# A cross-attention and FFN layer on one core: a new form of the FFN on TensorE, one PSUM bank for queries, scores in row tiles, and new orders on every engine

## The chip, the cores and the metric

The kernel runs on one core of a Trainium2 chip. The metric is the device time of one execution in microseconds; runs of the kernel before and after are compared on the same chip. The engines are called TensorE (PE in the profile, PEld for its weight loads), VectorE (DVE), ScalarE (ACT), GpSimd (POOL) and SyncE (SP, which here only issues DMAs).

## What is computed

Four batches of 2048 tokens of width 512 pass a cross-attention over 77 context tokens and then a factored FFN, each with a layer norm in front and a residual behind:

```python
x = x + xattn(layernorm(x), ctx, ctx, mask, Wq, Wk, Wv, Wo)   # 16 heads of 32, softmax over 77 keys
x = x + ffn(layernorm(x), Win, bin_, W1, b1, W2, b2, Wout, bout)

def ffn(x, ...):                                  # M = 64, INNER = 16
    s = einsum('btd,dm->btm', x, Win) + bin_      # 64 numbers a token
    h = relu(s[..., None] * W1 + b1)              # 64 x 16 numbers a token
    g = einsum('btmh,mh->btm', h, W2) + b2        # back to 64
    return einsum('btm,md->btd', g, Wout) + bout
```

Inputs and output are float32. The kernel keeps precision by splitting an operand into a high and a low fp16 part and adding three products (high-high, high-low, low-high): "three passes".

## The kernel before

The 8192 tokens are 16 groups of 512 (four tiles of 128). The program is a software pipeline of 20 steps, numbered -2 to 17. In step i five groups are in work: group i+2 is loaded, normalised and transposed (AHEAD: `x_statistics`, `x_normal`, `x_part`, `x_low`, `turn_x`), group i+1 gets its queries (FRONT: `q`, `q_part`, `q_low`), group i its softmax (SOFT), group i-1 the second half of its attention and its second norm (BACK), group i-2 its FFN (FFN). Steps -2 to 0 are `fill_step`, 1 to 13 `loop_step` (2 to 13 in a hardware loop of four steps a turn), 14 to 17 `drain_step`. Every engine has its own order of calls written out in these three functions; the engines run through them strictly in that order and meet at semaphores.

Softmax goes by halves: `logits(step, k)`, k = 0 to 7, makes the scores of one tile and eight heads in two PSUM banks; `maxima` (VectorE, L1287 and L1291) takes the row maxima and subtracts them, `exps` (ScalarE, L949), `sums` (VectorE, L1301), `divide` (GpSimd, L726), `p_part` (ScalarE, L957, the high part), `p_low` (GpSimd, L732, the low part), `turn_p` (SP, L479, a DMA transpose), and then `pv` (TensorE, L1661) for a pair of tiles. Calls with k from -4 to -1 belong to the last four halves of the group before. `a_part` and `a_low` split the result, `wo` (TensorE, L1606 into `mm_banks`) multiplies it, `residual` adds it to x and takes statistics (L1320, L1323), `h_means` gives mean and variance (L1332 to L1335), `back_rstd` (GpSimd, L685, L689) the scale and shift, `h_normal` and `h_part` (ScalarE, L929, L939) and `h_low` (GpSimd, L699) the normalised parts, `turn_h` (SP, L464) their transpose. `add_bout` (GpSimd, L709) adds the last bias ahead of time.

The FFN before: `ffn_in` (L1690) makes s for 512 tokens, the high and the low half of Win in two column tiles of 64, so that s stands in two 64-partition halves of one bank. `s_part` (ScalarE, L967) and `s_low` (VectorE, L1342, L1345) turn it into `s_parts`, high parts on 64 partitions and low parts on the other 64. `ffn_pre` (L1698) spreads eight elements of s over 128 partitions (16 inner units each) by a matmul with the 0/1 matrix `spread`, once for each of eight chunks, into the two `tr_banks`, which the queries use too; `relus` (ScalarE, L977) writes a chunk to `inner`, which has four slots. `ffn_g` (L1707) multiplies four chunks at a time with `w2_blocks`, fp32, in four column tiles of 32. `g_copy` and `g_low` split g, `ffn_out` (L1717) multiplies it in two passes (high and low part of g side by side on 128 partitions), `output` (VectorE, L1357) adds it.

PSUM: two `tr_banks` and two `mm_banks`, each pair a ring whose order of use is a written list (`TR_ORDER`, `MM_ORDER`); four `lg_banks` for scores. A matmul waits until the bank's last reader is done.

Of the kernel before, what the change touches and what calls it, by code (L numbers as in the profile page):

```python
# [39 lines left out]
P = 128  # L40
D = 512
# [16 lines left out]
MJ = M // J  # L58
# [4 lines left out]
IN_SLOTS = 4  # L63
# [11 lines left out]
TR_SETUP = [("ctxT", c) for c in range(C)] + [("inner", 0), ("inner", 1)] + [(w, c) for w in ("wkT", "wqT") for c in range(C)]  # L75
TR_ORDER = {
    FILL: (
        (LATE, "wvT", 0), (LATE, "wvT", 1), (LATE, "wvT", 2), (LATE, "wvT", 3), (LATE, "woT", 0), (LATE, "woT", 1),
        (LATE, "woT", 2), (LATE, "woT", 3), (FRONT, "q", 0), (FRONT, "q", 1), (FRONT, "q", 2), (FRONT, "q", 3),
    ),  # L80
    LOOP: (
        (FFN, "pre", 4), (FFN, "pre", 5), (FFN, "pre", 6), (FFN, "pre", 7), (FRONT, "q", 0), (FRONT, "q", 1),
        (FRONT, "q", 2), (FRONT, "q", 3), (BACK, "pre", 0), (BACK, "pre", 1), (BACK, "pre", 2), (BACK, "pre", 3),
    ),
    DRAIN: (
        (FFN, "pre", 4), (FFN, "pre", 5), (FFN, "pre", 6), (FFN, "pre", 7), (FRONT, "q", 0), (FRONT, "q", 1),
        (FRONT, "q", 2), (FRONT, "q", 3), (BACK, "pre", 0), (BACK, "pre", 1), (BACK, "pre", 2), (BACK, "pre", 3),
    ),
}
# [3 lines left out]
        (LATE, "v", 0), (LATE, "v", 1), (LATE, "v", 2), (LATE, "v", 3), (SOFT, "pv", 0), (SOFT, "pv", 1),  # L93
# [3 lines left out]
        (FFN, "g", 0), (FFN, "out", 0), (FFN, "out", 1), (FFN, "out", 2), (FFN, "out", 3), (BACK, "pv", 2),  # L97
        (BACK, "pv", 3), (BACK, "wo", 2), (BACK, "wo", 3), (SOFT, "pv", 0), (SOFT, "pv", 1), (SOFT, "wo", 0),
        (SOFT, "wo", 1), (BACK, "s", 0),
    ),  # L100
    DRAIN: (
        (FFN, "g", 0), (BACK, "pv", 2), (BACK, "pv", 3), (FFN, "out", 0), (BACK, "wo", 2), (BACK, "wo", 3),
        (SOFT, "pv", 0), (SOFT, "pv", 1), (SOFT, "wo", 0), (SOFT, "wo", 1), (FFN, "out", 1), (BACK, "s", 0),
        (FFN, "out", 2), (FFN, "out", 3),
# [49 lines left out]

def cuts():


    for n in range(PB):
        for h in range(2 * HC):
            first, last = max(KEYS * h, P * n), min(KEYS * (h + 1), P * (n + 1))  # L160
            if first < last:
                yield n, h, first - KEYS * h, first - P * n, last - first
# [1740 lines left out]
```

## Time and profile before

| | us |
|---|---|
| median of 3 runs (909.92 to 912.0) | 910.9 |
| the profiled execution | 910.64 |
| its span in the trace | 908.9 |
| TensorE busy | 774.3 (85%) |
| VectorE busy | 631.5 (69%) |
| GpSimd busy | 622.0 (68%) |
| ScalarE busy | 536.7 (59%) |
| mean granted TensorE clock, of full speed | 0.929 |

Busy times are unions of the instructions' spans. The trace gives each instruction's start and duration, and for idle time ahead of it what released it. Matmuls overlap: each of a row of 512-column passes lasts longer than the distance to the next, so work is counted by distances. The chain of waits follows the end of the program back, at each step to what released it.

### The profile page before, as it was taken

Reading aid. Unit: us, or ns where it says so; the run is one execution under the profiler, and the core shown is the slowest. Engines: PE = TensorE matmul, PEld = TensorE weight load, DVE = VectorE, ACT = ScalarE, POOL = GpSimd, SP = SyncE. Lnnn points to the kernel's source line nnn. Section 1 sums busy time; section 2 is a strip of 40 time slices with the busy share of each in tenths; the row PEclk is TensorE's granted clock in tenths of the full one; section 3 lists DMA queues with packets and bytes.
Section 4 is the critical chain, followed back from the end, with each engine's and each line's share of the span. In section 5 each row is a group of like instructions: output and inputs, shape, how many; then the busy total and the mean of one; then the engine's idle time right before and its main releaser. Section 6 shows DMA issues by size and latency. Waiting matters only on the chain.

```text
span 908.9 us, 16991 instructions
## 1 busy us (share of the span) xinstructions
PE 774.3 (85%) x5714; PEld 375.4 (41%) x5714; DVE 631.5 (69%) x1134; ACT 536.7 (59%) x833; POOL 622.0 (68%) x627
## 2 busy tenths in 40 slices
PE   5856789898989897998989896989989898988646
PEld 4423344353535343443535352544435353534121
DVE  2236668686868787687878686786878686878422
ACT  2345356757584857567574847566675757565513
POOL 7026486869586977669695868768696969686820
PEclk9979979899989999899999898998999899999978
DMA  8524474786769594876778685768668585645621
GB/s 323 145 48 81 92 125 86 128 176 115 169 119 187 105 186 84 154 168 128 151 118 172 135 182 78 167 131 155 148 129 175 106 174 106 104 117 93 142 49 76
DMA packets 329175, 121.03 MB, mean 133 GB/s; under 512 B 316783, under 2 KB 317447, under 8 KB 329083
## 3 DMA queue, kind: packets, MB, share of 16 engines
q1 hardware_dynamic: 328507, 119.22, 64.6%
q8 instruction: 50, 0.82, 0.4%
q10 hardware_dynamic: 576, 0.64, 0.2%
q14 instruction: 42, 0.34, 0.1%
HBM read 22.77 MB, written 16.78 MB: 44 GB/s over the span
## 4 chain that ended last, share of the span: by engine, by line
PE 71%; DVE 6%; issue 6%; DMA 5%; ACT 5%; POOL 4%; SPq 1%; ACTq 0%; POOLq 0%; DVEq 0%
PE tr_banks L1606 18%; PE mm_banks L1606 18%; PE lg_banks L1643 9%; PE mm_banks L1707 7%; PE mm_banks L1661 7%; PE lg_banks L1640 3%; PE tr_banks L1698 3%; PE mm_banks L1717 3%; ACT inner L977 2%; DMA xT<-x_parts 2%; DMA pT<-p_parts 2%; PE mm_banks L1598 2%; DMA probs<-in_mask_1x1xSxS_ik 1%; POOL p_parts L732 1%; DVE stats L1323 1%
## 5 line engine op out<-in xcount | busy, mean ns | idle before, releaser
L732 POOL TENSOR_TENSOR p_parts<-probs,p_parts 128x616 f16<-128x616 f32 x128 | 171.9, 1356 | 44.6 <-ACT p_parts L957 44.4
L1606 PE MATMUL tr_banks<-xT,wqT 128*128 128x512 f16 x768 | 181.1, 388 | 10.4 <-DMA xT<-x_parts 8.3
L1606 PE MATMUL mm_banks<-woT,aT 128*128 128x512 f16 x768 | 170.9, 379 | 7.2 <-issue 4.7
L726 POOL TENSOR_TENSOR probs<-probs,row_inv 128x616 f32<-128x616 f32 x128 | 153.9, 1217 | 5.0
L1643 PE MATMUL lg_banks<-k_blocks,qT 128*128 128x308 f16 x768 | 145.2, 304 | 0.0
L1287 DVE TENSOR_REDUCE row_max<-lg_banks 128x8 f32<-128x616 f32 x128 | 101.2, 791 | 47.1 <-PE lg_banks L1643 46.3
L957 ACT ACTIVATE p_parts<-probs 128x616 f16<-128x616 f32 x128 | 90.4, 709 | 50.2 <-POOL probs L726 44.1
L1606 PEld LDWEIGHTS tr_banks<-xT,wqT 128*128 128x128 f16 x768 | 74.0, 99 | 110.4 <-issue 32.3
L1291 DVE TENSOR_TENSOR probs<-lg_banks,row_max 128x616 f32<-128x616 f32 x128 | 102.4, 800 | 20.9 <-POOL p_parts L732 7.4
L949 ACT ACTIVATE probs<-probs 128x616 f32<-128x616 f32 x128 | 90.6, 711 | 43.6 <-DVE probs L1291 43.4
L1301 DVE TENSOR_REDUCE row_sum<-probs 128x8 f32<-128x616 f32 x128 | 96.5, 786 | 27.6 <-ACT probs L949 22.5
L1606 PEld LDWEIGHTS mm_banks<-woT,aT 128*128 128x128 f16 x768 | 72.9, 97 | 99.1 <-issue 15.7
L694 POOL TENSOR_TENSOR x_parts<-x_normed,x_parts 128x512 f16<-128x512 f32 x64 | 74.0, 1158 | 51.3 <-ACT x_parts L918 51.2
L977 ACT ACTIVATE inner<-tr_banks,inner_cols,w_div 128x512 f32<-128x512 f32 x128 | 92.5, 771 | 27.2 <-PE tr_banks L1698 26.6
L961 ACT ACTIVATE aT<-mm_banks 128x512 f16<-128x512 f32 x64 | 38.0, 594 | 108.8 <-PE mm_banks L1661 108.8
L1698 PE MATMUL tr_banks<-s_parts,spread 128*128 128x512 f16 x128 | 52.1, 465 | 53.4 <-DVE s_parts L1345 35.2
L685 POOL TENSOR_TENSOR rstd<-var_eps,neg_half 128x2 f32<-128x2 f32 x32 | 22.6, 707 | 105.3 <-DVE var_eps L1334 105.1
L1643 PEld LDWEIGHTS lg_banks<-k_blocks,qT 128*128 128x128 f16 x768 | 77.5, 101 | 36.7 <-issue 2.6
L709 POOL TENSOR_TENSOR xr<-xr,bout_rows 128x512 f32<-128x512 f32 x64 | 80.7, 1272 | 16.4 <-ACT h_space L929 16.4
L1640 PE MATMUL lg_banks<-mask_bias,ident 128*128 128x308 bf16 x256 | 79.9, 312 | 6.2 <-DVE probs L1291 5.6
L1707 PE MATMUL mm_banks<-inner,w_blocks 128*32 128x512 f32 x256 | 76.7, 799 | 9.0 <-issue 6.9
L699 POOL TENSOR_TENSOR h_space<-h_space 128x512 f16<-128x512 f32 x64 | 74.1, 1159 | 8.2 <-ACT h_space L939 8.2
(92 smaller groups left out, 997.8 us busy)
## 6 DMA issues: line engine op xcount, KB each, us to landing
xr<-in_x SPq DMA_DIRECT2D x32, 512.0 KB, 5.2
out_x<-xr SPq DMA_DIRECT2D x32, 512.0 KB, 3.2
v_now<-v_blocks SPq DMA_DIRECT2D x6, 384.0 KB, 2.9
pT<-p_parts SPq DMA_TRANSPOSE x128, 3.6
k_blocks<-kT_all SPq DMA_DIRECT2D x32, 38.5 KB, 3.9
pT<-in_L_xattn_Wk SPq DMA_DIRECT2D x1, 1024.0 KB, 9.1
wq_raw<-in_L_xattn_Wq SPq DMA_DIRECT2D x1, 1024.0 KB, 13.2
qT<-in_L_xattn_Wv SPq DMA_DIRECT2D x1, 1024.0 KB, 15.1
```

Of the source, the lines that this page charges most:

```text
L726: pool.tensor_tensor(block_of(k), block_of(k), inv, ALU.mult).then_inc(probs_ready, 1)
L732: pool.tensor_tensor(p_parts[:, k % PS, 1, 0:2 * LW], probs[:, k % 4, :], p_parts[:, k % PS, 0, 0:2 * LW], ALU.subtract).then_inc(p_lowere ...
L949: act.activation(probs[:, k % 4, :], probs[:, k % 4, :], ACT.Exp, scale=DK ** -0.5 / W_SCALE)\
L957: act.activation(p_parts[:, k % PS, 0, 0:2 * LW], probs[:, k % 4, :], ACT.Copy).then_inc(p_high, 1)
L977: tr.read(act.activation(inner[:, j % IN_SLOTS, :], tr.bank(step, "pre", j), ACT.Relu, bias=inner_cols[:, 1, j:j + 1], scale=w1_div[:, j:j ...
L1287: dve.tensor_reduce(top, logits, AX.X, ALU.max).then_inc(max_done, 1)
L1291: dve.tensor_tensor(probs_of(k), logits, top.unsqueeze(3).broadcast_to([P, 2, HC, KEYS]), ALU.subtract)\
L1301: dve.tensor_reduce(row_sum[:, u, :], probs[:, k % 4, :].rearrange("p (h k) -> p h k", k=KEYS), AX.X, ALU.add).then_inc(sum_done, 1)
L1606: last = pe.matmul(bank, stationary(a, c), moving(b, c), start=(n == 0), stop=(n == len(passes) - 1))
L1640: pe.matmul(bank.rearrange("p (h k) -> p h k", k=KEYS), ident16[:, :], mask_bias[:, g.slot, t, :].unsqueeze(1).broadcast_to([P, HC, KEYS]) ...
L1643: last = pe.matmul(bank, qT[:, g.parity, qp, c, rows], k_blocks[:, buffer, kp, c, :], start=False, stop=(m == 2))
L1707: last = pe.matmul(mm.bank(step, "g", 0)[group:group + DK, :], w2_blocks[:, j, :], inner[:, j % IN_SLOTS, :], start=(j < 4), stop=(j >= 4))
```

## The change

- **s twice on 128 partitions.** `win` holds Win twice side by side; `ffn_in` becomes the usual three passes of 128 columns, and s stands complete on partitions 0 to 63 and again on 64 to 127 of a bank of its own (`ffn_bank`, one of the former `tr_banks`). `s_part`, `s_low`, `s_parts`, `spread` and `ffn_pre` go.
- **Rectified from its bank.** Chunk j holds inner unit j of every m on the lower 64 partitions and unit j + 8 on the upper. `relus` reads `ffn_bank` itself, with w1 as scale and w1 * bin + b1 as bias (`inner_bias`). `inner` has eight slots (four of them in `wq_raw`). Four of the eight (`EARLY`) are rectified in the step of `ffn_in`, four at the start of the next.
- **W2 as diagonals.** `w2_blocks` is a 128 x 64 block per chunk; `ffn_g` waits for all eight chunks, then runs them in two column tiles of 64, into `ffn_bank` again. g and b2 need 128 partitions no more in parts: `ffn_out` has three passes (`wout` in high and low part, `b2_col` zero above 64). The DMAs that placed `wout` and `b2` in pieces go; six small loads of W1, b1, W2 halves and a second one each of bin and Wout come.
- **One bank for queries.** `q` uses the other `tr_bank` (`q_bank`) alone; each waits until `q_low` has read the one before (`q_read`).
- **Scores in two row tiles.** `k_blocks` keeps for each chunk two heads on 64 partitions in 154 columns, so a half has two mask passes of 308 columns as before and then twelve passes of 154 columns on 64 rows, alternating between the upper and lower rows (and the two banks), in place of six of 308 on 128. `keys` makes eight DMAs for four. `HEAD_AT` and the sorted cuts follow the new order of heads.
- **New orders** in all three step functions of every engine. Setup's weight transposes come before the pipeline in `TR_SETUP`; on SP the value copies move behind the x transposes.

```diff
 def ffn_in(step):
-                mm.wait_free(pe, step, "s", 0)
...
-                for n, pair in enumerate(zip(upper, lower)):
-                    for k, (a, c, b) in enumerate(pair):
-                        last = pe.matmul(bank[M * k:M * (k + 1), :], win[:, a, c, :], hT[:, :, b, c, :],
...
+                else:
+                    pe.wait_ge(g_read, step.group(-1).n)
+                three_passes(ffn_bank, lambda a, c: win[:, a, c, :, :].rearrange("p a m -> p (a m)"),
+                             lambda b, c: hT[:, :, b, c, :], C).then_inc(s_ready, 1)
+            def ffn_g(step):
+                pe.wait_ge(relu_done, J * step.group(-2).n + J)
+                for j in range(J):
+                    last = pe.matmul(ffn_bank[M * (j % 2):M * (j % 2 + 1), :], w2_blocks[:, j, :], inner[j], start=(j < 2),
+                                     stop=(j >= J - 2))
+                last.then_inc(g_ready, 1)
...
             def ffn_out(step, t):
-                for part in range(2):
-                    last = pe.matmul(mm.bank(step, "out", t), gT[:, part, P * t:P * (t + 1)], wout[:, :],
...
+                three_passes(mm.bank(step, "out", t), lambda a, c: gT[:, a, P * t:P * (t + 1)],
+                             lambda b, c: wout[:, b, :], 1).then_inc(mm_ready, 1)
...
             def q(step, o):
-                tr.wait_free(pe, step, "q", o)
+                if not (step.first(-1) and o == 0):
+                    pe.wait_ge(q_read, C * step.group(1).n + o)
...
             def logits(step, k):
                 for b in range(2):
-                    for m, (qp, kp) in enumerate(((0, 0), (0, 1), (1, 0))):
-                        last = pe.matmul(bank, qT[:, g.parity, qp, c, rows], k_blocks[:, buffer, kp, c, :],
-                                         start=False, stop=(m == 2))
+                    pe.matmul(lg_banks[:, k % 2, b, 0:LW].rearrange("p (h k) -> p h k", k=KEYS), ident16[:, :],
...
+                for m, (qp, kp) in enumerate(((0, 0), (0, 1), (1, 0))):
+                    for n in range(2):
+                        c = 2 * u + n
+                        for b in range(2):
+                            dims = slice(M * b, M * (b + 1))
+                            last = pe.matmul(lg_banks[:, k % 2, b, 2 * KEYS * n:2 * KEYS * (n + 1)],
+                                             qT[dims, g.parity, qp, c, rows], k_blocks[dims, buffer, kp, c, :],
+                                             start=False, stop=(m == 2 and n == 1))
...
+            def relus(step, j):
+                g = step.group(-1 if j < EARLY else -2)
+                if j == 0:
+                    act.wait_ge(s_ready, g.n + 1)
+                act.activation(inner[j], ffn_bank, ACT.Relu, bias=inner_bias[:, j:j + 1], scale=w1_div[:, j:j + 1])\
+                    .then_inc(relu_done, 1)
```

The new order of a steady step, by engine (a comma ends a call; numbers are k, t, o or j of the names above; "early" calls of the second half of a group as before have k from -4 to -1):

```text
TensorE: logits 0 1, q 0, ffn_g, logits 2 3, ffn_out 0 1 2 3, logits 4 5, pv of the old half, q 1, wo 2 3, q 2,
         logits 6, pv 0, logits 7, pv 1, q 3, wo 0 1, ffn_in
ScalarE: relus 4, p_part -4, relus 5 6 7, p_part -3, exps 0, q_part 0, exps 1, p_part -2, g_copy, p_part -1, exps 2,
         p_part 0 1, exps 3, a_part, a_part, p_part 2, exps 4, q_part 1, p_part 3, exps 5, q_part 2, h_normal 2 3,
         h_part 2, a_part, exps 6, a_part, h_part 3, x_normal 0, x_part 0, x_normal 1, x_part 1, q_part 3, exps 7,
         x_normal 2 3, x_part 2 3, relus 0 1, h_normal 0 1, relus 2, h_part 0, relus 3, h_part 1
VectorE: sums of the old tile, maxima 0 1, sums 0, g_low, maxima 2, output 0 1, maxima 3, output 2, q_low 0, output 3,
         sums 1, a_low, a_low, maxima 4 5, residual 2, q_low 1, residual 3, x_statistics 0, h_means, q_low 2, maxima 6,
         x_statistics 1, a_low, x_means, a_low, sums 2, maxima 7, residual 0 1, q_low 3, h_means
GpSimd:  p_low -4 -3, divide -2 -1, p_low -2 -1, divide 0 1, p_low 0, divide 2, p_low 1 2, divide 3, p_low 3, back_rstd,
         add_bout 2 3, h_low 2, front_rstd, h_low 3, x_low 0 1, divide 4 5, x_low 2, back_rstd, x_low 3, add_bout 0 1,
         h_low 0 1
SP:      turn_p -4 to -1, store 0, turn_p 0, store 1, reload 0, turn_p 1 2 3, reload 1, keys, turn_h 2 3,
         turn_x 0 to 3, turn_h 0 1, values
```

## Rows read from the trace of the kernel before

**Rows 1.** The page: busy us (share of the span) xinstructions; costliest groups (count | busy, mean ns).

```profile
PE 774.3 (85%) x5714; PEld 375.4 (41%) x5714; DVE 631.5 (69%) x1134; ACT 536.7 (59%) x833; POOL 622.0 (68%) x627
...
L1606 PE MATMUL mm_banks<-woT,aT 128*128 128x512 f16 x768 | 170.9, 379 | 7.2 <-issue 4.7
```

**Rows 2.** Stretches: start:end length, busy us (instructions) by engine, clock, DMA share, GB/s.

```profile
157.10:756.70 599.60, 546.58 (x4177) 263.71 (x4177) 463.86 (x829) 389.11 (x600) 455.23 (x457) 0.94 0.73 143
658.00:672.30 14.30, 10.84 (x49) 3.76 (x48) 9.57 (x17) 12.46 (x19) 13.51 (x14) 0.88 0.53 100
672.30:706.90 34.60, 34.06 (x302) 18.01 (x302) 28.57 (x52) 19.92 (x31) 24.17 (x26) 1.00 0.87 172
```

**Rows 3.** The chain of waits through one steady step: start us, us, what.

```profile
656.56 0.70 DVE xr L1320
...
664.37 2.55 PE mm_banks L1707 x8
...
667.59 0.39 PE lg_banks L1643 x3
...
682.53 2.08 PE mm_banks L1661 x72
...
685.77 0.32 issue
...
700.15 5.36 PE mm_banks L1606 x24
```

**Rows 4.** TensorE in order of time: start, us, operation [idle before, what ended it].

```profile
651.18 5.34 PE L1606 MATMUL mm_banks<-woT,aT 128*128 128x512 f16 x24
656.46 1.49 PE L1690 MATMUL mm_banks<-hT,win 128*64 128x512 f16 x12
657.88 0.31 PE L1640 MATMUL lg_banks<-mask_bias,ident 128*128 128x308 bf16 x1
...
661.45 0.60 PE L1698 MATMUL tr_banks<-s_parts,spread 128*128 128x512 f16 x2 [2.35 <-DVE s_parts L1345]
...
669.91 2.44 PE L1707 MATMUL mm_banks<-inner,w_blocks 128*32 128x512 f32 x8
```

**Rows 5.** GpSimd in order of time, the same step.

```profile
659.23 0.71 POOL L685 TENSOR_TENSOR rstd<-var_eps,neg_half 128x2 f32<-128x2 f32 x1 [0.64 <-DVE var_eps L1334]
...
660.17 1.22 POOL L726 TENSOR_TENSOR probs<-probs,row_inv 128x616 f32<-128x616 f32 x1
661.34 1.16 POOL L694 TENSOR_TENSOR x_parts<-x_normed,x_parts 128x512 f16<-128x512 f32 x1
...
668.26 2.67 POOL L732 TENSOR_TENSOR p_parts<-probs,p_parts 128x616 f16<-128x616 f32 x2
...
673.76 2.67 POOL L732 TENSOR_TENSOR p_parts<-probs,p_parts 128x616 f16<-128x616 f32 x2 [0.18 <-ACT p_parts L957]
```

**Rows 6.** ScalarE in order of time, the same step.

```profile
660.33 1.52 ACT L929 ACTIVATE h_space<-xr,shift,rstd 128x512 f32<-128x512 f32 x2 [0.54 <-POOL shift L689]
661.76 0.61 ACT L939 ACTIVATE h_space<-h_space 128x512 f16<-128x512 f32 x1
662.27 2.91 ACT L977 ACTIVATE inner<-tr_banks,inner_cols,w_div 128x512 f32<-128x512 f32 x4
```

**Rows 7.** The chain of waits where a probability part is transposed: start us, us, what.

```profile
488.08 1.28 SPq L479
...
493.26 2.15 PE mm_banks L1661 x72
```

**Rows 8.** SP's issues in order of time: start, us, operation.

```profile
692.46 2.60 SPq L438 DMA_DIRECT2D k_blocks<-kT_all  x4
```

**Rows 9.** Fill: the chain, TensorE in order; groups by line (busy, mean ns).

```profile
59.42 11.99 PE tr_banks L1606 x48
...
55.90 1.97 PE L1578 MATMUL tr_banks<-ident,hT 128*128 128x128 f32 x8 [8.90 <-DVE woT L1229]
...
L1276 DVE TENSOR_TENSOR qT<-tr_banks,qT 128x512 f16<-128x512 f32 x64 | 43.8, 685 | 12.6 <-ACT qT L943 11.1
```

More of the change, by code:

```diff
@@ L71 @@
 LOOPED = 4 * (GROUPS // 4 - 1)
[L75 to L89, printed above, removed]
+TR_SETUP = [(w, c) for w in ("ctxT", "wkT", "wqT", "wvT", "woT") for c in range(C)]
 MM_SETUP = [("k", c) for c in range(C)]
@@ new lines, in fill_step @@
+                if ahead:
+                    x_normal(step, 2)
+                if front:
+                    q_part(step, 3)
+                if ahead:
+                    x_part(step, 2)
+                    x_normal(step, 3)
+                    x_part(step, 3)
+                if soft:
+                    exps(step, 6)
+                    h_normal(step, 0)
+                if late:
+                    late_wo(step)
+                if soft:
+                    h_part(step, 0)
+                    exps(step, 7)
+                    h_normal(step, 1)
+                    h_part(step, 1)
@@ L1062, in loop_step @@
                     relus(step, 6)
+                if front:
+                    q_part(step, 0)
+                if back:
+                    p_part(step, -2)
+                if ffn:
                     relus(step, 7)
@@ L1126, in loop_step @@
                     relus(step, 1)
+                if soft:
+                    h_part(step, 1)
+                if back:
                     relus(step, 2)
+                if front:
+                    q_part(step, 3)
+                if back:
                     relus(step, 3)
@@ L1426, in loop_step @@
                     maxima(step, 1)
+                    sums(step, 0)
                 if ffn:
@@ L1429, in loop_step @@
                 if soft:
-                    sums(step, 0)
+                    maxima(step, 2)
                 if ffn:
@@ L1453, in loop_step @@
                     residual(step, 2)
+                if front:
+                    q_low(step, 1)
+                if back:
                     residual(step, 3)
@@ L1460, in loop_step @@
                 if front:
-                    q_low(step, 1)
+                    q_low(step, 2)
+                if soft:
+                    maxima(step, 6)
                 if ahead:
@@ L1515, in drain_step @@
                     h_counted(step, 1)
-                if soft:
-                    maxima(step, 6)
+                if front:
+                    q_low(step, 1)
                 if back:
@@ L1530, in drain_step @@
                     h_counted(step, 0)
[L1531 to L1532 removed]
+                if ffn:
+                    output(step, 1)
                 if soft:
                     h_means(step, 0)
[L1535 to L1538 removed]
+                    maxima(step, 7)
                 if ffn:
@@ L1721, in late_values @@
             def late_values(step):
-                weight(step, 2, "wvT", *range(C))
+                weight(SETUP, 2, "wvT", *range(C))
                 for b in range(B):
@@ L1726, in late_wo @@
             def late_wo(step):
-                weight(step, 3, "woT", *range(C))
+                weight(SETUP, 3, "woT", *range(C))
             def fill_step(step):
@@ L1788, in loop_step @@
                     logits(step, 4)
+                    logits(step, 5)
                 if back:
@@ L1804, in loop_step @@
                 if soft:
-                    logits(step, 6)
                     wo(step, 0)
```

750 lines of the change are left out of this document (296 added, 454 removed).

## The prediction

> **What bounds the kernel now.** I read the busy times first: TensorE 774.3 of 908.9 us, GpSimd 622.0 [rows 1]. TensorE is the fullest engine, but not full, so I looked for where it stands still. The twelve steady steps, from the end of the first FFN entry (157.1) to that of the thirteenth (756.7), take 599.6 us, or 49.97 each, TensorE busy 546.6 [rows 2]. One of them, from the end of `wo` at 651.18 + 5.34 = 656.52 (I call that point W) to the next at 700.15 + 5.36 = 705.51, is 48.99 us [rows 3, 4]; the mean of the twelve is 1 us longer, as some of them are, and I take that part as unchanged.
>
> Inside a step there are two halves. From 672.3 on TensorE is busy 34.06 of 34.60 us at clock 1.00; in the 14.3 us before that it is busy 10.84, at 0.88, while GpSimd is busy 13.51 of the 14.3 [rows 2]. That weak half is the FFN: `ffn_in` ends, the split of s runs on ScalarE and VectorE, and TensorE waits 2.35 us for `s_parts` [rows 4]; then it feeds ScalarE's rectifiers through two banks, and `g` runs at their pace (2.44 us for its second half [rows 4]). The chain of waits agrees: after W it goes over VectorE, GpSimd's rstd and ScalarE to the first `g`, and is then TensorE alone up to the next W [rows 3].
>
> **The change, TensorE's work.** Paces: a 512-column pass lasts 0.379 us [rows 1], and as 24 in a row last 5.34 [rows 4], the next starts every (5.34 - 0.379)/23 = 0.216; a 308-column one every 0.13 [rows 3].
> - Scores. Before: eight passes, 1.05 us a half. After: two mask passes (0.26) and twelve of 154 columns on half the rows. No row tile occurs in this trace. The nearest rows are the four column tiles of `pv`, 72 passes of 256 columns in 2.08 us, 0.029 each [rows 3] where one alone at 0.13 per 308 would be 0.108: nearly all of the overlap arrives. Overlapping in pairs gives 6 x 0.065 = 0.39, not at all 0.78.
> - Tile switches. `ffn_in` starts 0.10 us later than the pace of `wo` would have it (656.46 against 656.52 - 0.379 + 0.216 = 656.36), and the mask pass after it is also 0.10 late (657.88 against 656.46 + 1.49 - 0.379 + 0.21 = 657.78) [rows 4]. The scores now switch into row tiles and out again in each half: + 0.20. So a half is 0.85, with 1.24 as the other end; I take 0.85, since the tiles that the rows show do overlap: - 0.2 x 8 = - 1.6 us a step.
> - FFN. `ffn_in` becomes twelve full passes, 2.6 instead of 1.3 + 0.2 (+ 1.1); the eight `pre` passes go (- 1.7), with the waits at them; `ffn_out` has three passes for two (+ 0.9). `g`: a pair of fp32 passes takes 0.9 (high and low part, 0.44 each, from 2.44 us for what ran as one pair and two singles [rows 4]), so eight chunks in two column tiles are 3.6 us; before, 2.55 + 2.44 [rows 3, 4], mostly spent waiting.
> Together about 1 us less work in a step, and some 5 us of pacing gone.
>
> The Trainium skill speaks to both score terms. TensorEngine Tiling (Array Packing), under Tiling Modes, says that a change of tiling mode drains the array, a rule against this change; the 0.10 us above is that drain. TensorE: Matmul & The Clock Gate, Part 3, says that matmuls in different row groups start about 4 ns apart and run together; by it a half is 0.85 as well. No run here shows a row tile yet.
>
> **Where the gain goes.** The freed time counts only if nothing else is late, so I follow one step of the new orders from W.
> 1. VectorE's residual, statistics and one `q_low` stand after W as before; GpSimd begins the rstd at 659.23, W + 2.7 [rows 3, 5].
> 2. ScalarE. `ffn_in` ends at W + 2.7. The rectifiers read the bank directly, so s_part (ScalarE) and s_low (VectorE) are gone, and the 2.35 us wait [rows 4] with them. Eight of them at 0.70 (2.91 for four, less overlap [rows 6]) are 5.6; between them stand two h_normal (1.44), two h_part (1.2) [rows 6] and one p_part (0.6, taken like an h_part). The last ends near W + 11.6, and `ffn_g`, which waits for all eight, can start: TensorE has only logits 0 and 1 and q 0 (1.7 + 2.6) ahead of it, and q 0 needs the last x transpose, which GpSimd releases only after the rstd. So TensorE idles some 4.5 us there, about what it lost before.
> 3. GpSimd. From rstd to the fourth late probability part (`p_low` -1) it took 659.23 to 676.43, 17.2 us, with 0.18 idle [rows 5]. The new order moves divide 5 (1.17) and x_low 2 (1.12) ahead of rstd: 14.9, so W + 17.6 at best. But `p_part` -3 now stands behind the last rectifier (W + 12.2), and from there GpSimd still has p_low -3 to -1, two divides and a small product, 6.85 us (669.58 to 676.43 [rows 5]): W + 19.05.
> 4. From the end of p_low to the first `pv` passes 493.26 - 488.08 = 5.18 us, SP's issue and the transpose [rows 7]: `pv` of the old half can start at W + 24.2. TensorE would have been there at 11.6 + 3.6 + four halves of scores (3.4) + out (2.6) = W + 21.2. It waits 3 us.
> 5. From `pv` to the next W took 705.51 - 682.53 = 22.98 [rows 3]. The new order has q 1 in it (+ 2.6) and the two halves of scores are 0.4 shorter: 25.2, less 0.32 in which nothing ran there [rows 3]: 24.9. W + 49.1.
> 6. `pv` of the new half waits for p_low 3; its divide 2 waits for VectorE's sums 1, now behind g_low, two maxima, all four outputs and a q_low. I count it 0 to 1.1 late, take 0.5.
> Step: 49.6 (49.1 to 50.2) against 48.99: + 0.6 x 12 = + 7 us.
>
> What costs nothing: the single bank for queries (each q's readers are covered by other TensorE work, 5 us or more, in the steady step; uncovered it would cost 1.5 us each); eight key copies for four on SP every other step (2.6 us more by [rows 8]; what is queued behind them, the h transposes of tile 2, waits for `wo` 2 and the norm after it, and would else be late by that).
>
> **Fill and drain.** In fill, four q in a row on two banks took 11.99 us for 48 passes with nothing between [rows 9]. With one bank three of them wait for ScalarE and VectorE (VectorE's 0.69 [rows 9], taken for each, and 0.1 of gaps): + 4.5. Against that the x transposes stand before the value copies, and TensorE's 8.90 us wait for `woT` [rows 9] shrinks by some 5, of which the weight parts, now behind statistics, take 2 back: + 1.5 net (- 6 to + 6). At the end `ffn_in` (1.49 [rows 4]) grows by 1.1, twice that at the lower clock, the wait for s_parts (2.35) goes, `g` in one piece after the last rectifier costs 1.6 more, out 0.9: + 2 (- 2 to + 6).
>
> Sum: the profiled execution has 910.6 us (span 908.9); 910.6 + 7 + 1.5 + 2 = 921, as its median of 910.9 is the same within 0.3. I give 920.
>
> **Rivals.**
> - *GpSimd's floor* (faster). If ScalarE is never late, p_low -1 ends at W + 17.6, `pv` starts at W + 22.8, the step is 47.7 and nothing waits at step 6: - 1.3 x 12 = - 16, with fill and drain at + 4: 899; with those 6 better, 889. For it: GpSimd runs 13.51 of 14.3 us without ScalarE holding it now [rows 2]. Against: p_part -3 and -1 are placed behind rectifiers and g_copy.
> - *The clock* (slower). The weak half already runs at 0.88 [rows 2], a mix of the levels 2.4 and 1.2 GHz. The new idle piece of some 4.5 us is followed at once by q 0 and `g`, 6.2 us at full level. `g` ends at W + 15.2; g_copy and p_part -1 after it are 1.3; GpSimd comes to p_low -1 at W + 17.7, so 1.2 us of slack covers a short dip. It decides from there: if 6.8 us of TensorE time run at half level, `g` ends 3.4 later, p_low -1 and the step 2.2: 51.8, + 34 + 4: 948.
> - *The row tiles do not overlap* (the change doesn't do what it says). A half costs 1.24, more if weight loads don't hide either. Two halves behind `pv` count in full (+ 0.8), four ahead of it eat 1.6 of the 3 us wait: the step is 50.4, + 17 + 4: 931.
>
> **How the numbers follow.** The forecast has 0.45 (its own range 909 to 932), GpSimd's floor 0.32, the clock 0.14, no overlap 0.09. Two in ten are left out below 889 and above 948. About 0.2% is what a measurement can tell from no change here. Faster by more: the floor's 0.32 and 0.05 of the forecast's low end, 0.37. Within: 0.08, all from the forecast. Slower: 0.55.
>
> **What would show it.** Twelve score passes in 0.4 us behind two mask passes: the row tiles work; 0.8 or more: they don't. TensorE's wait at `pv` named as the transpose of p_parts, some 3 us in each step: step 4 is right; if instead `pv` follows without a wait, the floor or better. The wait at `g` named as ScalarE's rectifier; q 0 and `g` at 0.43 a pass: the clock. `g` near 3.6 us: its price holds. Wrong altogether if the step comes out under 47 us: then GpSimd's chain after W isn't what releases `pv`, and I have misread the new order.

## The result and the profile after

The kernel after takes 922.56 us (median of 4 runs, 920.35 to 923.94), the kernel before 910.63 on the same chip: ratio 1.0127, 95% interval 1.0103 to 1.015. The profiled execution, the slowest of the four, has a span of 921.8 us where before had 908.9, so 12.9 us are to be explained. The forecast of 920 came true; most of its terms did not, and the rest of this document is about that.

The page of after: busy us (share of the span) xinstructions, and the queries' group (count | busy, mean ns | idle before, what ended it).

```profile
PE 753.4 (82%) x6416; PEld 359.5 (39%) x6416; DVE 608.6 (66%) x1097; ACT 519.5 (56%) x816; POOL 615.7 (67%) x621
...
L1526 PE MATMUL tr_banks<-xT,wqT 128*128 128x512 f16 x768 | 211.4, 434 | 80.5 <-DMA xT<-x_parts 72.6
```

The queries' group in before:

```profile
L1606 PE MATMUL tr_banks<-xT,wqT 128*128 128x512 f16 x768 | 181.1, 388 | 10.4 <-DMA xT<-x_parts 8.3
```

TensorE is busy for 21 us less than in [rows 1] and the kernel is 13 us longer. Most of the new idle time has one name: 72.6 us in front of a query, for the transpose of `x_parts`, where before had 8.3. And the query passes, the same instructions as before, last 434 ns in the mean for 388, where `wo` next to them has 379.

Where the 12.9 us are, by the end of the first FFN entry (E1), of the thirteenth (E13), and the steps between, all read from TensorE in order of time:

| | before | after | difference | forecast |
|---|---|---|---|---|
| fill, up to E1 | 157.1 | 169.7 | +12.6 | +1.5 |
| ten ordinary steps, mean | 49.30 | 49.95 | +6.5 in all | +7 for all twelve |
| two steps at a turn of the hardware loop | 53.0, 53.6 | 50.3, 50.8 | -5.5 in all | 0 |
| behind E13 | 152.2 | 151.4 | -0.8 | +2 |

One ordinary step of after, TensorE in order of time (start, us, operation [idle before, what ended it]). W, the end of `wo` 1, is 611.94 + 5.34 = 617.28; the next is 662.27 + 5.34 = 667.61, 50.33 later.

```profile
611.94 5.34 PE L1526 MATMUL mm_banks<-woT,aT 128*128 128x512 f16 x24
617.12 2.75 PE L1526 MATMUL tr_banks<-hT,win 128*128 128x512 f16 x12
619.71 0.44 PE L1558 MATMUL lg_banks<-mask_bias,ident 128*128 128x308 bf16 x2
620.08 0.58 PE L1565 MATMUL lg_banks<-k_blocks,qT 64*128 64x154 f16 x12
620.59 0.45 PE L1558 MATMUL lg_banks<-mask_bias,ident 128*128 128x308 bf16 x2
...
626.42 5.30 PE L1526 MATMUL tr_banks<-xT,wqT 128*128 128x512 f16 x12 [4.87 <-DMA xT<-x_parts]
631.65 2.21 PE L1613 MATMUL tr_banks<-inner_low,w_blocks 128*64 128x512 f32 x8
633.69 1.88 PE L1613 MATMUL tr_banks<-wq_raw,w_blocks 128*64 128x512 f32 x8
635.51 0.44 PE L1558 MATMUL lg_banks<-mask_bias,ident 128*128 128x308 bf16 x2
...
639.36 1.47 PE L1526 MATMUL mm_banks<-wout,gT 128*128 128x512 f16 x6 [0.62 <-DVE xr L1291]
...
642.46 2.15 PE L1584 MATMUL mm_banks<-pT,v_now 128*32 128x256 f16 x72
...
662.27 5.34 PE L1526 MATMUL mm_banks<-woT,aT 128*128 128x512 f16 x24
```

The stretches of that step: start:end length, busy us (instructions) of PE, PEld, DVE, ACT and POOL, granted clock, DMA share, GB/s.

```profile
621.50:626.42 4.92, 0.05 (x3) 0.01 (x1) 1.65 (x4) 4.92 (x9) 4.84 (x6) 0.90 0.59 108
626.42:631.64 5.22, 5.22 (x12) 1.63 (x12) 1.99 (x3) 3.99 (x7) 4.26 (x6) 0.50 0.77 175
631.64:667.61 35.97, 34.62 (x342) 17.10 (x342) 29.46 (x54) 19.82 (x32) 25.08 (x26) 0.99 0.72 152
```

TensorE stands still for 4.92 us, then the granted clock is 0.50 for the whole of q 0 (1.2 GHz, the lower level), which takes 5.30 us where q 1 to q 3 take 2.76; then it is 0.99. In the thirteen loop steps q 0 takes 4.1 to 5.3 us. Over the 14.3 us of this step that answer to the weak half of [rows 2] (618.76 to 633.06) the clock is 0.76, where [rows 2] has 0.88. Before, q 0 had 2.76 in each of these steps but the first.

VectorE, ScalarE and GpSimd in the same step, each in order of time:

```profile
619.74 1.02 DVE L1277 TENSOR_SCALAR var_eps<-mean_var 128x2 f32<-128x2 f32 x1
```

```profile
626.99 2.11 ACT L914 ACTIVATE wq_raw<-tr_banks,inner_bias,w_div 128x512 f32<-128x512 f32 x3
...
636.21 0.71 ACT L902 ACTIVATE p_parts<-probs 128x616 f16<-128x616 f32 x1
```

```profile
617.09 2.39 POOL L675 TENSOR_TENSOR probs<-probs,row_inv 128x616 f32<-128x616 f32 x2
619.58 1.15 POOL L643 TENSOR_TENSOR x_parts<-x_normed,x_parts 128x512 f16<-128x512 f32 x1
620.84 0.70 POOL L634 TENSOR_TENSOR rstd<-var_eps,neg_half 128x2 f32<-128x2 f32 x1
621.61 0.20 POOL L638 TENSOR_TENSOR shift<-minus_mean,rstd 128x2 f32<-128x2 f32 x1
621.76 1.15 POOL L643 TENSOR_TENSOR x_parts<-x_normed,x_parts 128x512 f16<-128x512 f32 x1
...
637.00 1.35 POOL L681 TENSOR_TENSOR p_parts<-probs,p_parts 128x616 f16<-128x616 f32 x1 [1.91 <-ACT p_parts L902]
```

The chain of waits reads from there: x_low 2 (ends 620.73), rstd, x_low 3 (622.91), its transpose (626.42), q 0 at half clock, `g` (635.57), g_copy, VectorE's first outputs, and then TensorE's own `ffn_out` (639.36) and scores up to `pv` (642.46). The other way to `pv`, on which the prediction had it wait, runs beside this one: g_copy, ScalarE's last probability part (636.92), GpSimd's p_low -1 (638.35), its transpose. It ends no later, as no wait stands at `pv`.

The fill of after, TensorE in order of time:

```profile
28.31 1.97 PE L1498 MATMUL tr_banks<-ident,wq_raw 128*128 128x128 f32 x8 [3.82 <-DVE wqT L1162]
...
36.75 16.40 PE L1518 MATMUL mm_banks<-aT,inner_low 128*77 128x512 f32 x32 [0.89 <-ACT aT L825]
...
57.89 1.46 PE L1498 MATMUL tr_banks<-ident,hT 128*128 128x128 f32 x8 [3.87 <-DVE woT L1173]
...
61.44 4.80 PE L1526 MATMUL tr_banks<-xT,wqT 128*128 128x512 f16 x12 [2.09 <-DMA xT<-x_parts]
67.66 2.76 PE L1526 MATMUL tr_banks<-xT,wqT 128*128 128x512 f16 x12 [1.42 <-DVE qT L1219]
71.84 2.76 PE L1526 MATMUL tr_banks<-xT,wqT 128*128 128x512 f16 x12 [1.42 <-DVE qT L1219]
```

Against [rows 9]: the wait for `woT` fell from 8.90 to 3.87 as forecast, but the values before it start later and take longer (36.75 and 16.40; before 32.19 and 13.93), and the four queries take 17.3 us (61.4 to 78.8) for 11.99. The clock has a part in the values. The first query began at a low clock in before too, so most of what the queries lose are the three waits, 1.42 us each. Stretches of the first values and of the first query, columns as above, of after and then of before:

```profile
36.75:44.00 7.25, 7.25 (x12) 2.31 (x13) 0.49 (x1) 0.59 (x1) 0.00 (x0) 0.66 0.89 222
...
61.44:66.24 4.80, 4.80 (x12) 1.53 (x12) 2.27 (x9) 0.00 (x0) 1.21 (x2) 0.56 0.09 16
```

```profile
32.19:46.10 13.91, 13.91 (x34) 4.91 (x35) 2.06 (x3) 1.78 (x3) 0.00 (x0) 1.00 0.32 93
59.42:63.00 3.58, 3.58 (x10) 1.30 (x11) 2.18 (x4) 0.00 (x0) 0.00 (x0) 0.59 0.00 0
```

### The profile page after: what moved, and what is told of

It reads as the page before. It is cut to its first block, busy times and chain, and to the rows that moved or that the text cites. A ratio compares the mean times of both kernels' runs of the same rounds, so it can differ in the third digit from the quotient of the medians.

```text
span 921.8 us, 17971 instructions
## 1 busy us (share of the span) xinstructions
PE 753.4 (82%) x6416; PEld 359.5 (39%) x6416; DVE 608.6 (66%) x1097; ACT 519.5 (56%) x816; POOL 615.7 (67%) x621
## 4 chain that ended last, share of the span: by engine, by line
PE 45%; POOL 15%; DVE 13%; DMA 11%; issue 8%; ACT 6%; POOLq 0%; DVEq 0%; ACTq 0%; SPq 0%
PE tr_banks L1526 15%; PE mm_banks L1526 13%; DMA xT<-x_parts 7%; PE tr_banks L1613 6%; PE mm_banks L1584 4%; POOL p_parts L681 4%; POOL x_parts L643 3%; DMA pT<-p_parts 3%; POOL probs L675 3%; DVE xr L1291 2%; POOL xr L658 2%; PE mm_banks L1518 2%; DVE row_max L1230 2%; PE lg_banks L1565 2%; POOL h_space L648 1%
## 5 line engine op out<-in xcount | busy, mean ns | idle before, releaser
L1526 PE MATMUL tr_banks<-xT,wqT 128*128 128x512 f16 x768 | 211.4, 434 | 80.5 <-DMA xT<-x_parts 72.6
L1526 PEld LDWEIGHTS tr_banks<-xT,wqT 128*128 128x128 f16 x768 | 79.1, 108 | 195.5 <-issue 124.2
L894 ACT ACTIVATE probs<-probs 128x616 f32<-128x616 f32 x128 | 90.8, 710 | 51.7 <-DVE probs L1234 50.8
L888 ACT ACTIVATE qT<-tr_banks 128x512 f16<-128x512 f32 x64 | 37.7, 589 | 79.8 <-PE tr_banks L1526 79.8
L1584 PE MATMUL mm_banks<-pT,v_now 128*32 128x256 f16 x2304 | 73.0, 278 | 9.8 <-DMA pT<-p_parts 9.7
L1565 PE MATMUL lg_banks<-k_blocks,qT 64*128 64x154 f16 x1536 | 76.7, 233 | 0.0
L1558 PE MATMUL lg_banks<-mask_bias,ident 128*128 128x308 bf16 x256 | 57.8, 308 | 17.3 <-DVE probs L1234 13.0
L1263 DVE SCALAR_TENSOR_TENSOR xr<-mm_banks,xr 128x512 f32<-128x512 f32 x64 | 44.1, 689 | 37.4 <-PE mm_banks L1526 37.3
L874 ACT ACTIVATE h_space<-xr,shift,rstd 128x512 f32<-128x512 f32 x64 | 48.9, 806 | 33.5 <-POOL shift L638 33.3
L1584 PEld LDWEIGHTS mm_banks<-pT,v_now 128*32 128x32 f16 x2304 | 59.1, 98 | 19.2 <-issue 14.7
```

The costliest lines, as they stand in the source:

```text
L894: act.activation(probs[:, k % 4, :], probs[:, k % 4, :], ACT.Exp, scale=DK ** -0.5 / W_SCALE)\
L1526: last = pe.matmul(bank, stationary(a, c), moving(b, c), start=(n == 0), stop=(n == len(passes) - 1))
L1565: last = pe.matmul(lg_banks[:, k % 2, b, 2 * KEYS * n:2 * KEYS * (n + 1)], qT[dims, g.parity, qp, c, rows], k_blocks[dims, buffer, kp, c, ...
L1584: last = pe.matmul(bank[rows, cols], v_now[:, buffer, CUTS.index(cut), DK * (2 * b + vp):DK * (2 * b + vp + 1)], pT[:, pair, b, pp, n, :], ...
```

## The experiments

Ratios are to the kernel before, run beside these kernels on the same chip (medians 911.38, 911.35 and 909.31); "E1" and "steps" are of the profiled execution.

**The single bank in the fill.**

```diff
+        def bank_of(step, o):
+            return tr_banks[:, o % 2, :] if phase_of(step) == FILL else q_bank
...
-                three_passes(q_bank, ...
+                three_passes(bank_of(step, o), ...
```

> The changed kernel, but in the fill steps -1 and 0 the queries take turns in two banks (the FFN's bank is idle there). The span of the changed kernel is 12.9 us longer, and its first FFN entry ends at 169.7 us where it was 157.1: nearly all of the loss lies in the fill. Theory A (the single bank): the four queries of step -1 took 61.4 to 78.8 instead of 59.4 to 71.4, so 5.4 of the 12.6 are its price; they should run in 12 us again and the time fall by 4.5 to 6 us, to 917. Theory B (the new orders of the fill): the queries are quicker but the x transposes of the next group, or GpSimd, are late anyway; the time falls by under 1.5 us.

916.18 us (913.09 to 919.73), ratio 1.0069 (1.0042 to 1.0095). The queries run without gaps again, in one row:

```profile
61.09 12.44 PE L1529 MATMUL tr_banks<-xT,wqT 128*128 128x512 f16 x48 [1.83 <-DMA xT<-x_parts]
```

E1 is 161.8, 7.9 earlier. So the one bank costs 6.4 us of the kernel by the medians and 5.3 by the ratios, and it costs them in the fill. The profiled execution, the fastest of the six, is 3 us shorter behind E1 too, where this edit changes nothing; that part is scatter.

**The weight parts of VectorE ahead of the statistics.**

```diff
 # VectorE, fill_step
                 if late:
                     key_lows(step)
+                    wq_lows(step)
...
                     x_means(step)
-                if late:
-                    wq_lows(step)
```

> The changed kernel, but in step -2 VectorE splits the query weights ahead of the x statistics, as it did before the change. Theory: the values' matmuls started at 36.75 us instead of 32.2 because the weight transposes wait for these splits, which stand behind 3.3 us of statistics now; they should start near 33 and the first query and the end come 3 to 4.5 us earlier, 918 to 920. Rival: the first query waits for the x transposes, which start from the same statistics; what the values gain the x transposes lose, and the time stays within 1 us of 922.6.

923.94 (921.43 to 924.77), ratio 1.0134 (1.0101 to 1.0167): nothing gained, the rival's outcome. The values start at 38.66, later still. ScalarE shows why (in order of time):

```profile
32.72 1.52 ACT L853 ACTIVATE x_normed<-xr,shift,rstd 128x512 f32<-128x512 f32 x2 [5.22 <-POOL shift L628]
...
35.18 1.05 ACT L825 ACTIVATE aT<-tr_banks 128x512 f32<-128x512 f32 x2
```

With the statistics later on VectorE, ScalarE waits 5.22 us at the normalization of x 0, and the copies of wv (`aT` in the profile's names) stand behind it.

**The weight parts of both engines.** The edit above, and on ScalarE:

```diff
             def late_values(step):
-                for c in range(C):
-                    wv_copy(step, c)
...
                     wq_parts(step)
+                    for c in range(C):
+                        wv_copy(step, c)
```

> The kernel after with the weight parts ahead of the statistics of x in the first filling step on both engines that read them: VectorE's low parts of wq as in the run that moved these alone, and ScalarE's four copies of wv, which in that run stood behind a normalization of x 0 that waited 5.2 us for rstd. Theory (two in-order queues each held TensorE; both have to be moved): the values start near 33 instead of 36.7 and run at 13.9 instead of 16.4 us, as TensorE no longer idles 3.8 us before them; the first FFN entry ends at 163 to 166 instead of 169.7, the time falls by 4 to 6: 916 to 919. Rival (the x transposes or the woT evictions set the first query anyway): the values come earlier and the first FFN entry doesn't, 920 to 924.

916.07 (915.05 to 919.82), ratio 1.0081 (1.0055 to 1.0107). TensorE's values:

```profile
32.86 13.93 PE L1517 MATMUL mm_banks<-aT,inner_low 128*77 128x512 f32 x32 [0.89 <-ACT aT L825]
```

They start 3.9 earlier and take 2.5 less. E1 is 166.6, 3.1 earlier, just short of the 163 to 166 that were expected; by the ratio (1.0127 to 1.0081) the kernel gains some 4 us. So moving VectorE's part alone gained nothing, and moving both did: each queue in its turn held TensorE. (ScalarE's part alone was not run.) The first query starts 6.3 us earlier (55.12 for 61.44), but in the second group of the fill the one bank takes some of that back: its third query waits 5.64 us where after has 2.92.

```profile
98.21 5.30 PE L1525 MATMUL tr_banks<-xT,wqT 128*128 128x512 f16 x12 [5.64 <-DVE qT L1219]
```

**TensorE kept busy ahead of q 0.**

```diff
+            def filler(step, n):
+                pe.wait_ge(q_read, C * step.group(1).n)
+                for k in range(n):
+                    pe.matmul(q_bank, woT[:, 0, 0, 0:P], woT[:, 0, 0, :], start=True, stop=True)
...
                 if front:
+                    filler(step, 24)
                     q(step, 0)
```

> The changed kernel with 24 more matmuls (512 columns, results never read) in each of the 13 loop steps, on TensorE just ahead of query 0, where it waits some 6 us for the x transposes; they take 5.2 us at full clock. It adds work and no result. Theory C (the clock): query 0 takes 5.3 us instead of 2.6 since TensorE has idled ahead of it; with the filler it runs at full clock, g starts up to 2.6 us earlier, and as the chain of waits passes through both, a step is 1.6 us shorter (from there on the transposes of the probabilities would hold it) to 2.6: 888 to 902. Theory D (the prediction's step 4: GpSimd's chain releases pv whatever TensorE does before): q 0 is faster, but pv waits for its transposes by as much; the time stays within 5 us of 922.6. If the filler is in the way, it is slower than 922.6.

925.62 (923.11 to 927.88), ratio 1.0161 (1.0124 to 1.0199). q 0 takes 2.75 us in every step, as the clock theory says, and six of the twelve steps take 48.0 to 48.2. But the two at a turn of the loop take 53.4 and 55.5, and the last steps of a turn 49.8 to 51.9. At a turn, TensorE in order of time:

```profile
370.28 0.44 PE L1563 MATMUL lg_banks<-mask_bias,ident 128*128 128x308 bf16 x2 [1.96 <-issue]
370.65 0.44 PE L1570 MATMUL lg_banks<-k_blocks,qT 64*128 64x154 f16 x7
372.98 0.38 PE L1570 MATMUL lg_banks<-k_blocks,qT 64*128 64x154 f16 x5 [1.89 <-issue]
```

Twice some 1.9 us in which the engine waited for nothing that the profile shows. The kernel after has one such wait, of 1.81 us, at this turn, and behind it a wait at q 0 that is the shorter for it (3.06 us). Here the added matmuls come behind the waits and are on the path.

**The same, not at the turn.**

```diff
                 if front:
+                    if step.v in (3, 4, 5) and not isinstance(step.i, int):
+                        filler(step, 24)
                     q(step, 0)
```

> The kernel after with 24 added matmuls of 512 columns ahead of q 0 (their result is read by nobody), but only in the second, third and fourth step of each turn of the hardware loop, not in the first one, where the run with them in every step lost 3 to 5 us behind the fetch of instructions. Theory F (q 0 at half clock costs 2 us in an ordinary step, and the loss of that run was the filler standing in the way at the turn): ordinary steps 48.0 to 48.3, first steps of a turn 50.3 to 51.5 as in the kernel after, nine steps of some 1.5 to 2 us less: 906 to 913. Rival (what the filler gains in one step comes back in the next as a wait at pv, so the mean of a turn stays): 919 to 924.

914.95 (908.47 to 918.04; 10 runs), ratio 1.0027 (0.9997 to 1.0057): by the ratios 9 us less than after, and 2 us above what theory F allowed. One of its steps (W = 663.99), TensorE and then GpSimd in order of time:

```profile
668.29 5.35 PE L1545 MATMUL tr_banks<-woT 128*128 128x512 f16 x24
673.48 2.75 PE L1526 MATMUL tr_banks<-xT,wqT 128*128 128x512 f16 x12
...
687.32 2.15 PE L1589 MATMUL mm_banks<-pT,v_now 128*32 128x256 f16 x72 [0.19 <-DMA pT<-p_parts]
```

```profile
680.73 2.67 POOL L681 TENSOR_TENSOR p_parts<-probs,p_parts 128x616 f16<-128x616 f32 x2
```

The step is 48.25. GpSimd's last two p_low now run as one piece with no wait for ScalarE, and end at W + 19.4. Of the nine steps with filler, seven take 48.1 to 48.9 and two, each the one behind a turn, 51.3 and 51.4. In these two TensorE waits at `pv`, where the rival put the loss. In one of them the transpose of the last p_parts takes 5.32 us, TensorE waits 1.88 for it, and `pv` runs in 3.60 instead of 2.15:

```profile
439.19 3.60 PE L1589 MATMUL mm_banks<-pT,v_now 128*32 128x256 f16 x72 [1.88 <-DMA pT<-p_parts]
```

Why that transpose is slower there was not followed.

**A slot of x_parts for each tile.** In the step from W = 667.61 ScalarE waits 2.45 us for a transpose before it may write `x_parts` again, and rstd starts at W + 4.8 instead of W + 3.5.

```profile
670.61 0.63 ACT L863 ACTIVATE x_parts<-x_normed 128x512 f16<-128x512 f32 x1 [2.45 <-DMA xT<-x_parts]
```

```diff
-        x_parts = sb("x_parts", [P, 2, 2, D], F16)
+        x_parts = sb("x_parts", [P, T, 2, D], F16)
```

(with the index `t` for `t % 2` in its four uses, and one wait in the place of two)

> The changed kernel with four buffers in place of two for the split x tiles, so that ScalarE's x_part 2 and 3 no longer wait for the transposes of tiles 0 and 1 (34.4 us of such waits in all). Theory E: the third x_low ends 1.2 us earlier, GpSimd's rstd starts 1 to 1.7 us earlier, query 0's wait for the x transposes falls from 6.0 to some 4.3 us and the step by 1 to 1.7 us: 900 to 909. Rival: the transposes stand in SP's queue one behind the other anyway, or the clock takes back what the shorter wait gives; the time stays within 4 us of 922.6.

917.14 (913.38 to 918.38; 10 runs), ratio 1.006 (1.0044 to 1.0077), mean step 49.50 for 50.06: -5.4 us, between what the two theories said. TensorE:

```profile
672.52 5.27 PE L1524 MATMUL tr_banks<-xT,wqT 128*128 128x512 f16 x12 [4.50 <-DMA xT<-x_parts]
```

The long waits (up to 6.0 us) become 4.3 to 4.8, and q 0 still takes 4.2 to 5.3: a shorter idle piece of this size doesn't keep the clock.

**The scores back on 128 rows.**

```diff
-HEAD_AT = [HC * (place // 2 % 2) + 2 * (place // HC) + (place + place // 2) % 2 for place in range(2 * HC)]
+HEAD_AT = list(range(2 * HC))
...
-                            last = pe.matmul(lg_banks[:, k % 2, b, 2 * KEYS * n:2 * KEYS * (n + 1)],
-                                             qT[dims, g.parity, qp, c, rows], k_blocks[dims, buffer, kp, c, :],
+                        last = pe.matmul(bank, qT[:, g.parity, qp, c, rows], k_blocks[:, buffer, kp, c, :],
```

> The kernel after with one part undone: the scores go back to 128 rows, six passes of 308 columns for two heads each, with the wide blocks of keys and their four copies. Rows measured so far: a half takes 0.87 to 0.89 us start to start in row tiles and took 1.24 us before... the difference of one half is about 0.37 us, eight halves a step, some 3 us of TensorE a step. Theory H (TensorE waits 6 us ahead of q 0 in each step, so what runs ahead of that wait costs nothing): the halves that lie between g and pv are under the wait for p_low or beside GpSimd's work, so most of it is hidden: step 50.1 to 50.9, 922 to 932. Rival, T (the chain behind g goes through all halves, so the whole 3 us return): 12 x 3 = 36 us, 950 to 960.

925.41 (918.01 to 929.21), ratio 1.0142 (1.007 to 1.0215); mean step 50.05 for 50.06. Theory H: what the row tiles save is all or mostly covered; the interval leaves room for some 8 us. The waits of TensorE (engine, line, waited for: us in total, times, longest), of after and of this run:

```profile
PE tr_banks L1526 <- DMA xT<-x_parts: 72.6, 16, 6.0
```

```profile
PE tr_banks L1525 <- DMA xT<-x_parts: 53.5, 14, 4.4
```

The wait at q 0 takes up 19.1 us. A half took 1.05 here (672.34 to 673.39) for 0.88, so 128 halves have 22 us more work: most of what went into the work came out of that wait. Only two of the eight halves of a step stand ahead of q 0, and what covers the six behind it was not followed. (The 1.24 in the expectation was the prediction's upper bound for the new form, not a time of the old one; with 1.05 the rival would have been 922.6 + 12 x 8 x 0.17 = 939, still outside.)

**The kernel before with the same filler.** Ten matmuls in its own idle piece, the wait at `s_parts` of [rows 4].

```diff
             def ffn_pre(step, j):
+                tr.wait_free(pe, step, "pre", j)
                 if j == 0:
+                    if not isinstance(step.i, int):
+                        for k in range(10):
+                            pe.matmul(tr.bank(step, "pre", 0), woT[:, 0, 0, 0:P], woT[:, 0, 0, :], start=True, stop=True)
                     mm.wait_read(pe, step, "s", 0)
-                tr.wait_free(pe, step, "pre", j)
```

> The kernel before with 10 added matmuls of 512 columns in its own wait, at the statistics of the state behind the values (2.35 us idle in the row of the trace), in the steps of the hardware loop; their result is read by nobody. It tells what the clock costs the kernel before. Theory: the idle piece there is short, and the granted clock was .88 only in the stretch of 14 us around it; what is at half level is a part of g and the scores, 0.3 to 1 us a step: 900 to 908. Rival (TensorE's matmuls there are already at full level, filler takes as long as the wait): 909 to 913; if the filler lies in the way, up to 920.

899.17 (894.08 to 902.21), ratio 0.9876 (0.9824 to 0.9928), a little better than the theory's 900 to 908. The stretch that answers to the weak half of [rows 2] (W + 1.5 to W + 15.8), and the group of `g`:

```profile
644.89:659.19 14.30, 12.31 (x60) 4.73 (x59) 9.57 (x17) 13.04 (x20) 13.50 (x14) 1.00 0.64 87
```

```profile
L1710 PE MATMUL mm_banks<-inner,w_blocks 128*32 128x512 f32 x256 | 70.1, 649 | 10.0 <-issue 7.1 <-ACT inner L977 3.0
```

In before that group is

```profile
L1707 PE MATMUL mm_banks<-inner,w_blocks 128*32 128x512 f32 x256 | 76.7, 799 | 9.0 <-issue 6.9 <-ACT inner L977 2.0
```

The clock is 1.00 for 0.88, a pass of `g` takes 649 ns for 799, and ordinary steps fall from 49.30 to 47.90. So the clock cost the kernel before 1.4 us a step as well; it was not a loss that only the change brought.

**The helping edits together.** Two banks in the fill, the slots of x_parts and 18 filler matmuls not at the turn; then the same with the weight parts of both engines moved.

> The kernel after with three edits together: the queries of the filling steps alternate two banks (alone -6.4 us), x_parts in four buffers (alone -5.4 us), and 18 added matmuls of 512 columns ahead of q 0 in the second to fourth step of a turn (their result is read by nobody). If the three are separate places (fill, the chain to q 0, the clock of q 0): 922.6 - 6.4 - 5.4 - 6 to 10 = 901 to 905, below the kernel before. If the second and third share the same time (both shorten the same wait, and behind it GpSimd's chain sets a step of 47.7 to 48.0): 905 to 912, the same as before.

902.31 (898.27 to 904.44), ratio 0.9899 (0.9843 to 0.9954); E1 162.9; ordinary steps 47.8 to 48.6 but for one of 51.1.

> All edits that helped in one kernel: the weight parts moved on both engines, two banks for the queries of the filling steps, x_parts in four buffers, and 18 added matmuls of 512 columns, whose result is read by nobody, ahead of q 0 in the second to fourth step of a turn. The run with the last three had 902.3 and ended its first FFN entry at 162.9. Theory (the parts of the fill add up): first FFN entry at 157 to 159, 896 to 899. Rival (the fill is then held by another chain, the loads of x or the mask): 901 to 903.

894.37 (889.75 to 901.42), ratio 0.9815 (0.9773 to 0.9857); E1 156.9, 6.0 before that of the run above and as early as in the kernel before. The parts of the fill add up. This beats both kernels, but not clearly the kernel before with filler: the two intervals overlap. The profiled execution is the slowest of the four (901.42); three of its ordinary steps take 51.1 to 51.2, each with the wait of 1.9 us at `pv` and a `pv` of 3.8 us, as in the step of that run above.

The steps of four kernels side by side, by the ends of `ffn_in` (the fifth and the ninth stand at a turn):

```
before             49.8 49.0 50.0 48.9 53.0 49.0 49.0 49.4 53.6 49.1 49.0 49.8
after              50.0 49.0 50.5 50.7 50.3 49.7 50.6 48.5 50.8 50.3 51.4 48.7
after  + filler    50.0 48.3 48.1 48.3 50.7 51.3 48.1 48.9 50.0 51.4 48.1 48.4   (not at the turn)
before + filler    48.4 47.7 48.3 47.3 52.7 47.7 47.8 47.6 53.0 47.7 48.8 47.7
```

## Why the prediction was right in its sum and wrong in its terms

**Terms of TensorE's work.** All held. A half of the scores starts 0.88 after the one before (619.71 to 620.59; forecast 0.85 against 1.24), so row tiles overlap, and that rival is out: twelve passes span 0.58 with the tail. (The Trainium skill, TensorE: Matmul & The Clock Gate, Part 3, has it that matmuls in different row groups start some 4 ns apart and run together; this trace agrees: the second of a pair mostly starts 3 to 4 ns behind the first.) `g` took 3.86 in the step shown (631.65 to 635.51, forecast 3.6) and 3.65 in most, `ffn_in` 2.59 (2.6).

**Step 1, rstd.** Forecast W + 2.7; it starts at W + 3.56, in four of the twelve at W + 4.6 to 4.8. GpSimd's own order sets it. Divide 5, which the new order has ahead of rstd, ends at 619.48 (W + 2.2) and x_low 2 behind it at 620.73 (W + 3.45): I took both out of the time behind rstd and didn't ask whether they end by W + 2.7. `var_eps` lasts 1.02 us here instead of 0.17, but rstd would have stood behind x_low 2 even so. In the four late steps `var_eps` takes 0.17, and x_low 2 comes late by a wait of its own (the reuse of `x_parts`), which I didn't count either; the run with more slots prices that at 5.4 us.

**Step 2, rectifiers.** The last one ends at 629.10, W + 11.8 (forecast 11.6). But `g` didn't wait for it: it started at W + 14.4, behind q 0. I had the size of the idle piece right (4.5 forecast, 4.87 here), and that q 0 needs the last x transpose. But I let `g` start when the rectifiers end, as if q 0 were done by then at full pace. In fact the transpose lets q 0 start only at W + 9.1, and at half clock q 0 ends at W + 14.4.

**Step 3, p_low -1.** Forecast W + 19.05; W + 21.1 here. With the filler, W + 19.4. So the term was right for a TensorE at full clock, and q 0's 2.5 us, less some slack, are what it missed.

**Step 4, the wait at `pv`.** Forecast: 3 us in each step. TensorE's 72.6 us stand at q 0, and `pv` of the old half follows the scores with no wait in the step shown and with 0.2 us at most in the others. This step failed: with q 0 late and slow, TensorE itself came to `pv` at W + 25.2, where I had W + 21.2. All waits at `pv` together, those of the new half included (us in total, times, longest):

```profile
PE mm_banks L1584 <- DMA pT<-p_parts: 9.7, 15, 1.6
```

From p_low -1 to `pv` took 4.1 (638.35 to 642.46), when TensorE came to it by its own work, and 3.9 with filler, when it waited 0.19 for the transpose. I had taken 5.18 from one place [rows 7].

**Step 5.** From `pv` to the next W 25.15, forecast 24.9. Held; and the 0.5 of step 6 is in it, as a wait of 0.73 at `pv` of the new half.

**The step.** At full clock the forecast's chain, with 19.4 and 3.9 as the run with filler has them, gives 19.4 + 3.9 + 24.9 = 48.2, and most steps with filler have 48.0 to 48.4; the transposes were 1.3 too long in the sum and GpSimd's rival of 47.7 lies closer than I allowed (the kernel with all edits has 47.8 in its quickest steps). The low clock of q 0 then takes what that saves: ordinary steps are 49.95, 0.65 above before, for +0.6 forecast. Two errors that cancel: a transpose too dear and a q 0 too cheap.

**The clock rival** had the right mechanism, begun at the right place, and the wrong size: not 6.8 us at half level (q 0 and `g`) but q 0 alone, 1.3 to 2.5 us longer, about 1.7 us a step by the run with filler not at the turn (49.95 against 48.1 to 48.4 in most steps). And I held it against the change alone, though [rows 2] showed 0.88 in before; that row was worth 1.4 us a step to the kernel before, which I didn't price.

**The turn.** "The mean of the twelve is 1 us longer, as some of them are, and I take that part as unchanged": this cost 5.5 us of the sum. The two long steps of before are waits without a releaser in front of `g`; after, TensorE waits at q 0 anyway and they vanish in that. This is read from the rows; that they come back where filler takes the place of the wait at q 0 agrees with it. The waits of before and after that have no releaser:

```profile
PE mm_banks L1707 <- issue: 6.9, 2, 3.6
```

```profile
PE lg_banks L1558 <- issue: 3.3, 2, 1.8
```

**The fill** is the worst term: +12.6 for +1.5, outside its own range (-6 to +6). The single bank alone is worth 7.9 at E1 (forecast +4.5 for one group; there are two groups of queries in the fill, and I counted one). The `woT` wait shrank by 5.0 as forecast, but the weight parts behind the statistics took 7 back at the end of the values, not 2: they start 4.6 later, with 3.8 us of waiting for the wq parts where before had 0.97, and take 16.4 instead of 13.9, their first 7 us at clock 0.66. With both mended (and more slots for `x_parts`) E1 is that of before.

**The drain** was -0.8 for +2, within its range; it wasn't taken apart.

So 920 came out of +1.5 where 12.6 was, 0 where -5.5 was, and +2 where -0.8 was. The errors cancel, and that the sum came true is luck. The steady step was right by less than its own errors.

## What to carry to other kernels

Idle time of TensorE has two prices, the wait and the slower work behind it: read the granted clock of the stretch behind each wait, in the kernel before as well, and price it before an order is changed. A buffer or an early step that is free in the steady state has to be costed once more in the fill, for every group that passes it, and a step that is moved takes its waits along. Where a sum comes out right, look at its terms by stage; here the fill, the turn and the wait at `pv` were wrong.

## What the runs showed that I had not expected

- Ten 512-column matmuls that nobody reads, in a wait of 2.35 us, made the kernel before 1.2% faster (911.35 to 899.17). In the kernel after, 24 of them in every loop step made it no faster (925.62 for 922.56), since at the loop's turn they stood on the path.
- After an idle piece of 4.87 us the next 5.22 us of TensorE had a granted clock of 0.50, then 0.99. In the thirteen loop steps, behind idle pieces of 3.0 to 6.0 us, q 0 took 4.1 to 5.3 us for 2.76.
- `var_eps`, two numbers on 128 partitions, takes 0.17 us or about 1.0 (mean 188 ns before, 411 after). The long ones end with a GpSimd instruction beside them: 619.74 + 1.02 = 620.76, and x_low 619.58 + 1.15 = 620.73; before, GpSimd was waiting for `var_eps` at that point [rows 5]. In the twelve steps `var_eps` is long in the seven in which x_low 2 was running when it began, and ends with it each time; in the five in which x_low 2 began later it takes 0.17. That the one holds up the other was not tested by an edit.
- From the end of the first `wo` to E1 the kernel after takes 50.8 us for 46.5; with the two banks alone it is 48.7, in the run with all edits 50.7 still. Mending both causes of the fill doesn't remove it, and it stays open.
